# Two score passes as matmul pairs on 64-row halves, with rows of six products kept twice

## The edit

Six of the nine products of parts are kept: query part 0 with key parts 0, 1 and 2, part 1 with 0 and 1, part 2 with 0. That is 48 rows, and with the two rows of the maximum 50, which fit in 64. The query rows are held twice, in partitions 0 to 49 and 64 to 113. The key rows are held once for each half of the keys, the first 512 in the lower partitions and the last 512 in the upper. The two matmuls of a pair use one half of the array's rows each and write to two banks. Key tile numbers become `t + 4n` in place of `2t + n`. All heads' maxima go by a ScalarE copy and two DMAs. The DRAM copies have the rows already repeated. The zero padding and GpSimd's memsets of ones are gone; VectorE sets ones early. ScalarE's queue issues the upper halves of the first key rows and of head 1; the load of the first bias stands after the first key rows on SyncE's queue.

```diff
-            sp.dma_start(qs[0:KC, h % ROWS, :], qsrc).then_inc(s_rl[h % ROWS], 16)
-            sp.dma_start(ks[0:KC, h % ROWS, :], ksrc).then_inc(s_rl[h % ROWS], 16)
+            for n in range(2):
+                rows = slice(n * HALF, n * HALF + KC)
+                sp.dma_start(qs[rows, h % ROWS, :], q_rows[h]).then_inc(s_rl[h % ROWS], 16)
+                sp.dma_start(ks[rows, h % ROWS, :], k_rows[h, :, n * S // 2:(n + 1) * S // 2]).then_inc(s_rl[h % ROWS], 16)
...
+        def load_direct_k(eng, h, m, n):
+            first = n * HALF + ROW0[m]
+            eng.dma_start(ks[first:first + SHARE[m] * HD, h, :],
+                          parts_k[h * HD:(h + 1) * HD, 0:SHARE[m], n * S // 2:(n + 1) * S // 2]).then_inc(s_rl[h], 16)
...
+                for j in range(1, G):
+                    sp.wait_ge(s_p1[j], 1)
+                load_direct_k(sp, 0, 2, 0)
+                sp.wait_ge(s_p2, G)
+                load_direct_k(sp, 0, 1, 0)
+                sp.wait_ge(s_p3, G)
+                load_direct_k(sp, 0, 0, 0)
                 sp.wait_ge(s_bs0, 16 * RB)
                 load_bias(sp, 0)
-                sp.wait_ge(s_p3, G)
                 for m in range(NPART):
-                    load_direct_k(0, m)
-                for m in range(NPART):
-                    load_direct_k(1, m)
-                for m in range(NPART):
-                    load_direct_q(1, m)
+                    load_direct_q(sp, 1, m, 0)
+                    load_direct_k(sp, 1, m, 0)
                 load_bias(sp, 1)
-                sp.dma_start(k_parts.rearrange("h d n t -> (h d) n t"), parts_k[:, :, :]).then_inc(s_pst, 16)
                 for m in range(NPART):
                     store_q(m)
+                    store_k(m)
...
-                    sp.dma_start(qs[MR, h % ROWS, :].rearrange("n (t q) -> n t q", q=P),
-                                 mT[:, h % 2, :]).then_inc(s_mr[h % ROWS], 16)
+                    for n in range(2):
+                        sp.dma_start(qs[n * HALF + KC:n * HALF + KC + MPART, h % ROWS, :].rearrange("n (t q) -> n t q", q=P),
+                                     mT[:, h % 2, :]).then_inc(s_mr[h % ROWS], 16)
...
-                        if not by_copy(h):
-                            load_max(h)
+                        load_max(h)
...
-                    if k == ONES_AT:
-                        pool.wait_ge(s_wl, E)
-                        for i in range(ROWS):
-                            nc.gpsimd.memset(ks[MR, i, :], 1.0).then_inc(s_one, 1)
-                        pool.wait_ge(s_one, ROWS)
...
-                        nc.tensor.matmul(ps[:, n, :], qs[0:KC, h % ROWS, t * P:(t + 1) * P],
-                                         ks[0:KC, h % ROWS, n * 512:(n + 1) * 512],
-                                         start=True, stop=True).then_inc(s_s, 1)
+                        nc.tensor.matmul(ps[:, n, :], qs[n * HALF:n * HALF + KC, h % ROWS, t * P:(t + 1) * P],
+                                         ks[n * HALF:n * HALF + KC, h % ROWS, :], start=True, stop=True,
+                                         tile_position=(n * HALF, 0)).then_inc(s_s, 1)
...
-                        kt = 2 * t + n
-                        nc.tensor.matmul(ps[:, key_bank(k) + n, :], ks[0:MR.stop, h % ROWS, kt * P:(kt + 1) * P],
-                                         qs[0:MR.stop, h % ROWS, :], start=True, stop=True).then_inc(s_t, 1)
+                        rows = slice(n * HALF, n * HALF + KC + MPART)
+                        nc.tensor.matmul(ps[:, key_bank(k) + n, :], ks[rows, h % ROWS, t * P:(t + 1) * P],
+                                         qs[rows, h % ROWS, :], start=True, stop=True,
+                                         tile_position=(n * HALF, 0)).then_inc(s_t, 1)
...
+                for j in range(1, G):
+                    act.wait_ge(s_p1[j], 1)
+                act.wait_ge(s_one, 2)
+                load_direct_k(act, 0, 2, 1)
+                act.wait_ge(s_p2, G)
+                load_direct_k(act, 0, 1, 1)
+                act.wait_ge(s_p3, G)
+                load_direct_k(act, 0, 0, 1)
...
                 tanh(act, 0)
+                for m in range(NPART):
+                    load_direct_q(act, 1, m, 1)
+                    load_direct_k(act, 1, m, 1)
```

More of the change, by code:

```diff
@@ L39, in fused_layer @@
     MPART = 2
-    KC = NPART * NPART * HD
-    RPART = KC // NPART
+    HALF = P // 2
+    SHARE = (3, 2, 1)
+    ROW0 = (0, 3 * HD, 5 * HD)
+    KC = sum(SHARE) * HD
     VC = COL_TILE
@@ L52, in fused_layer @@
     HIGHEST = 3.0e38
-    q_parts = nc.dram_tensor("q_parts", (H, NPART, HD, Q), BF16).ap()
-    k_parts = nc.dram_tensor("k_parts", (H, HD, NPART, S), BF16).ap()
+    q_rows = nc.dram_tensor("q_rows", (H, KC, Q), BF16).ap()
+    k_rows = nc.dram_tensor("k_rows", (H, KC, S), BF16).ap()
     bias_dram = nc.dram_tensor("bias_rel", (HCOL, REL), F32).ap()
@@ L79, in fused_layer @@
         qs = sb("qs", [P, ROWS, Q], BF16)
-        ks = sb("ks", [P, ROWS, S], BF16)
+        ks = sb("ks", [P, ROWS, S // 2], BF16)
         bias = sb("bias", [P, BIAS_BUF, BW])
@@ L136, in fused_layer @@
         s_vz = sem("v_and_ones_step")
-        s_z = sem("key_padding_zeroed")
-        s_zq = sem("query_padding_zeroed")
+        s_one = sem("ones_rows_ready")
         s_stats = sem("stats_done")
@@ L178, in fused_layer, with load_direct_q @@
         s_wl = sem("w1_rest_done")
-        s_one = sem("ones_rows_ready")
         s_rl = [sem(f"rows_loaded{i}") for i in range(ROWS)]
-        MR = slice(3 * COL_TILE, 3 * COL_TILE + MPART)
-        PAD = P // 2
         def rows_count(h):
-            return 32 * (h // ROWS + 1) + (32 * (NPART - 1) if h % ROWS < 2 else 0)
+            return 64 * (h // ROWS + 1) + (64 * (NPART - 1) if h % ROWS < 2 else 0)
         def load_rows(sp, h):
-            qsrc = bass.AP(q_parts.tensor, h * NPART * HD * Q, [[Q, NPART * HD], [0, NPART], [1, Q]])
-            ksrc = bass.AP(k_parts.tensor, h * NPART * HD * S, [[0, NPART], [S, NPART * HD], [1, S]])
-            sp.dma_start(qs[0:KC, h % ROWS, :], qsrc).then_inc(s_rl[h % ROWS], 16)
-            sp.dma_start(ks[0:KC, h % ROWS, :], ksrc).then_inc(s_rl[h % ROWS], 16)
+            for n in range(2):
+                rows = slice(n * HALF, n * HALF + KC)
+                sp.dma_start(qs[rows, h % ROWS, :], q_rows[h]).then_inc(s_rl[h % ROWS], 16)
+                sp.dma_start(ks[rows, h % ROWS, :], k_rows[h, :, n * S // 2:(n + 1) * S // 2]).then_inc(s_rl[h % ROWS], 16)
+        def load_direct_q(eng, h, m, n):
+            first = n * HALF + ROW0[m]
+            eng.dma_start(qs[first:first + SHARE[m] * HD, h, :],
+                          part(0, m)[h * HD:(h + 1) * HD].unsqueeze(1).to_broadcast([HD, SHARE[m], Q])).then_inc(s_rl[h], 16)
+        def load_direct_k(eng, h, m, n):
+            first = n * HALF + ROW0[m]
+            eng.dma_start(ks[first:first + SHARE[m] * HD, h, :],
+                          parts_k[h * HD:(h + 1) * HD, 0:SHARE[m], n * S // 2:(n + 1) * S // 2]).then_inc(s_rl[h], 16)
         def load_bias(sp, h):
@@ L208, in unit_banks @@
             return (2, 3) if u in EARLY_PAIR else (B_GATE, B_UP)
-        def by_copy(h):
-            return h < 2 or h == H - 1
         def max_loads(h):
-            return 16 * sum(not by_copy(i) for i in range(h % ROWS, h + 1, ROWS))
+            return 32 * (h // ROWS + 1)
         def unit_before(u):
@@ L323, in fused_layer @@
         SUM_AT = [b + 1 for b in WEIGHT_AT]
-        ONES_AT = 2
         SPLIT_AT = [None, None, None, None, 0, 0, 1, 2]
@@ L398, in before, with key_tile @@
             return k - 1 if k < FOUR else k - 2
+        def key_tile(t, n):
+            return t + QT * n
         def is_step(k):
@@ L447, in store_bias, with store_k @@
                         sp.dma_start(dst[:, n, :], part_n).then_inc(done, 16)
[L449 to L455, removed]
-                def store_q(m):
-                    sp.dma_start(q_parts.rearrange("h n d t -> n h d t")[m], part(0, m)).then_inc(s_pst, 16)
+                def store_q(m):
+                    dst = bass.AP(q_rows.tensor, (2 * KC + ROW0[m]) * Q,
+                                  [[KC * Q, H - 2], [SHARE[m] * Q, HD], [Q, SHARE[m]], [1, Q]])
+                    src = part(0, m)[2 * HD:P, :].unsqueeze(1).to_broadcast([P - 2 * HD, SHARE[m], Q])
+                    sp.dma_start(dst, src).then_inc(s_pst, 16)
+                def store_k(m):
+                    dst = bass.AP(k_rows.tensor, (2 * KC + ROW0[m]) * S,
+                                  [[KC * S, H - 2], [SHARE[m] * S, HD], [S, SHARE[m]], [1, S]])
+                    sp.dma_start(dst, parts_k[2 * HD:P, 0:SHARE[m], :]).then_inc(s_pst, 16)
                 sp.dma_start(x_own[:, :, :], x_q).then_inc(s_x[0], 16)
@@ L466, in _ @@
                 sp.dma_start(w2s[:, :, :, :], w2T).then_inc(s_w2, 16)
-                sp.wait_ge(s_z, ROWS)
-                sp.wait_ge(s_zq, 1)
+                sp.wait_ge(s_one, 2)
                 sp.wait_ge(s_p1[0], 1)
```

(46 more changed lines are left out.)

## What the kernel has to compute

```python
xn = _layernorm(x)                       # x: (4, 1024, 128) float32
k, v, q = split(xn @ w_in, 3)            # 16 heads of width HD = 8
scores = einsum('bhqd,bhkd->bhqk', q, k) / sqrt(8) + bias[None]   # bias of key - query distance
attn = einsum('bhqk,bhkd->bhqd', softmax(scores), v)
a, g = split(attn @ w_gate + b_gate, 2)
# 8 experts of width 256, the two best by softmax of xn @ router_w.T, each weighted
h = einsum('td,eid->tei', xn, w1); y = h[..., I:] * silu(h[..., :I])
x = x + a * sigmoid(g) + einsum('tei,ehi,te->th', y, w2, combine)
```

## The kernel as it stood

| what | value |
|---|---|
| time, median of 3 runs | 192.48 us (191.67 to 192.99) |
| profiled execution | 192.22 us, its span 190.4 us |
| PE busy | 173.5 us (91%) |
| VectorE (DVE) busy | 165.6 us (87%) |
| ScalarE (ACT) busy | 138.2 us (73%) |
| GpSimd (POOL) busy | 128.2 us (67%) |
| chain that ended last, by engine | PE 65%, DVE 17%, DMA 7%, issue 5%, ACT 3% |
| q1, the queue of SyncE | 20.74 MB, 40.4% of 16 engines |

### One profiled run, no edit

How to read it: one execution, slowest core, us unless ns; L and a number is a source line. 1 busy time by engine, 2 the same in 40 slices (tenths; PEclk the granted TensorE clock), 3 DMA queues, 4 the chain that set the end, 5 groups by cost and what they waited for, 6 DMA issues and landing times.

```text
span 190.4 us, 4824 instructions; the slowest of 8 cores (186.7 to 190.4 us)
## 1 busy us (share of the span) xinstructions
PE 173.5 (91%) x1687; PEld 99.5 (52%) x1687; DVE 165.6 (87%) x458; ACT 138.2 (73%) x212; POOL 128.2 (67%) x141
## 2 busy tenths in 40 slices
PE   3977957998998999999999999999999999988993
PEld 3842744786863444655455456545544444434563
DVE  6696657899899999899989998999999999989823
ACT  4679570322237898879887988888889898998931
POOL 8409029394369968677976888698979989980000
PEclk9999996699999999999999999999999999999999
DMA  5995075839940526151525245251605510000001
GB/s 103 290 278 214 19 196 51 311 115 222 242 142 13 146 76 175 31 176 25 177 41 162 47 155 135 67 156 60 173 32 183 134 70 4 0 4 0 5 0 55
DMA packets 7930, 21.36 MB, mean 112 GB/s; under 512 B 1406, under 2 KB 3458, under 8 KB 7778
## 3 DMA queue, kind: packets, MB, share of 16 engines
q1 hardware_dynamic: 7362, 20.74, 40.4%
q10 hardware_dynamic: 544, 0.31, 0.5%
HBM read 18.95 MB, written 1.64 MB: 108 GB/s over the span
## 4 chain that ended last, share of the span: by engine, by line
PE 65%; DVE 17%; DMA 7%; issue 5%; ACT 3%; SPq 1%; ACTq 0%; DVEq 0%
PE ps L717 14%; PE ps L677 12%; PE ps L702 12%; DVE biased_s L917 9%; PE ps L264 8%; PE ps L203 4%; PE ps L205 4%; PE ps L204 4%; DMA x_keys<-x_k 3%; DVE z L934 3%; DMA ks<-parts_k 2%; PE ps L615 2%; PE ps L759 1%; PE ps L635 1%; DVE weighted L272 1%
## 5 line engine op out<-in xcount | busy, mean ns | idle before, releaser
L591 POOL TENSOR_TENSOR z<-st,bias 128x512 f32<-128x512 f32 x70 | 88.4, 1282 | 16.9 <-ACT st L1055 16.9
L917 DVE CUSTOM_DVE_ANT_0 biased_s<-ps,bias 128x512 f32<-128x512 f32 x128 | 82.7, 685 | 7.1 <-PE ps L677 6.4
L1062 ACT ACTIVATE pT<-z 128x1024 f32<-128x1024 f32 x64 | 67.2, 1059 | 0.3
L1055 ACT COPY st<-ps 128x512 f32<-128x512 f32 x70 | 39.7, 588 | 16.0 <-PE ps L702 14.7
L677 PE MATMUL ps<-ks,qs 72*128 72x512 bf16 x128 | 41.5, 390 | 5.3 <-DMA ks<-parts_k 2.7
L717 PE MATMUL ps<-pT,vu 128*32 128x128 f32 x1024 | 41.0, 278 | 0.9 <-ACT oT L1037 0.9
L934 DVE TENSOR_TENSOR z<-ps,bias 128x512 f32<-128x512 f32 x58 | 38.6, 685 | 1.4 <-PE ps L702 1.2
L702 PE MATMUL ps<-qs,ks 98*128 98x512 bf16 x128 | 38.7, 384 | 0.9 <-DMA qs<-mT 0.7
L717 PEld LDWEIGHTS ps<-pT,vu 128*32 128x32 f32 x1024 | 24.3, 109 | 22.3 <-issue 20.1
L677 PEld LDWEIGHTS ps<-ks,qs 72*128 72x128 bf16 x128 | 11.5, 100 | 20.5 <-DVE negmax L917 11.5
L237 ACT ACTIVATE th<-ps 128x512 f32<-128x512 f32 x16 | 9.5, 595 | 16.9 <-PE ps L205 16.9
(11 more groups left out here) (113 smaller groups left out, 164.5 us busy)
## 6 DMA issues: line engine op xcount, KB each, us to landing
bias<-bias_rel SPq DMA_DIRECT2D x16, 704.0 KB, 6.4
bias<-w1T SPq DMA_DIRECT2D x4, 512.0 KB, 9.9
ks<-k_parts SPq DMA_DIRECT2D x14, 144.0 KB
w2s<-w2T SPq DMA_DIRECT2D x1, 1024.0 KB, 15.0
qs<-q_parts SPq DMA_DIRECT2D x14, 72.0 KB
k_parts<-parts_k SPq DMA_DIRECT2D x1, 768.0 KB, 7.4
q_parts<-parts_q SPq DMA_DIRECT2D x3, 128.0 KB, 7.0
ks<-parts_k SPq DMA_DIRECT2D x6, 48.0 KB
```

The costliest lines, as they stand in the source:

```text
L591: nc.gpsimd.tensor_tensor(z[:, k % Z_BUF, n, :], st[:, at % ST_BUF, :], bias[:, (k // QT) % BIAS_BUF, off:off + Q], ALU.add).then_inc(s_ga, 1)
L917: nc.vector.tensor_tensor_reduce(biased_s[:, n, :], ps[:, n, :], bias[:, h % BIAS_BUF, off:off + 512], -1.0, HIGHEST, ALU.add, ALU.min, ne ...
L1055: nc.scalar.copy(st[:, at % ST_BUF, :], ps[:, key_bank(i // 2) + i % 2, :]).then_inc(s_mvd, 1)
L1062: nc.scalar.activation(pT[:, k % PT_BUF, :, :], z[:, k % Z_BUF, :, :], ACT.Exp).then_inc(s_e, 1)
```

## On the chip

New time over old: 1.055, so slower.

The changed kernel takes 203.0 us (median of 4 runs, 201.88 to 204.43) against 192.7 us before; the ratio is 1.055, 95% interval 1.046 to 1.065. The forecast was 192.9 us with a range to 196.0, so the time lies far outside.

What follows compares the result with a forecast made beforehand. TensorE and VectorE were both taken as nearly full where the paired matmuls act. The sum was 192.5 + 0.7 + 1.5 + 0.8 - 2.6 = 192.9 us, range 189.5 to 196.0.

Steps and rivals of the forecast that it cites:

- 26 us of TensorE time given back: Score matmul pairs: row halves side by side give TensorE back some 0.2 us for each of 128 pairs, 26 us in all.
- The late start: Before the first key scores: 0.7 us from the later first bias and about 1.5 us from late maxima of head 0.
- 0.7 for the first bias: First bias issued after all SyncE key issues, about 25.5 us instead of 23.12; key rows land earlier, first maximum 0.7 us later.
- The bubble in front of the key scores: Head 0's maximum transfers wait behind SyncE's issues, landing near 54.5 us, wanted at 53.1: about 1.5 us before every engine.
- The gain: Whole loop: VectorE keeps its work, its idle time is 2.4 us of 40 and 1.2 of 35; 2 to 3 us gained.
- The maxima of the last head: In the drain: the last head's maxima also travel by transfer, costing about 0.8 us.

## Review

### Why the prediction was wrong

The main cause of the slowdown on the slowest core is TensorE's granted clock, which fell to half once the score matmuls ran in pairs, together with a late start. On core 5 the first key scores came 6.2 us later and the loop took 6.8 us longer; in the mean of the eight cores it was 5.6 and 2.2 us. Against a slowest span of 202.6 us for the changed kernel, running every score matmul over the whole array in turn, without pairs, gave 197.9 us on the slowest core that was not held at a third clock level of 0.81; taking the late first bias and the late first maxima out as well gave 193.0 us. The kernel before had 190.4 us.

- **The clock was taken as given. This is the step that failed.** The forecast counted 26 us of TensorE time given back and never asked what the clock does when the array has less to do; the cost of a lower clock stood at nothing, without a reason. Once two matmuls of 48 or 50 rows run side by side, the score matmuls keep the array at work for 0.39 us a pair instead of 0.60 us. After the expert work, on core 5, the granted clock fell from 1.00 to 0.50 at about 154 us and stayed there for some 25 us, and the loop took 132.8 us instead of 126.0. TensorE was busy 4.97 of 5 us from 145 to 150 us and 4.55 of 5 us from 150 to 155 us, where the fall begins. That the pairs cause it is shown from two sides: with whole-array matmuls in turn the clock was 1.00 from 65 to 185 us on all six cores not held at 0.81, and with the late pairs issued twice it was 1.00 from 140 to 175 us on all eight, where the changed kernel lost it on seven of eight between 140 and 180 us. What it is about the pairs (the rows in use, or matmuls placed on 64 rows) was not separated.
- **The late start was put at 2.2 us (0.7 for the first bias, 1.5 for the maxima); it was 5.6 us.** The first bias has the larger part: the first maximum moved from 28.7 to 32.1 us, 3.4 us. The transfer was issued about 4 us later on core 5 (26.18 against 22.28 us), it had not landed when the first scores were ready, and VectorE stood 3.96 us. The forecast had set earlier key rows against a later bias. With the bias put ahead of the key rows the first maximum still came only at 31.3 us: then the rows land late. Some of that is a wait for zeroed rows which that kernel adds, 0.8 us on core 5.
- **The bubble in front of the key scores was forecast at 1.5 us; it was 2.2 us, and the near size is in part luck.** The reload of head 2 came at 43.6 us (forecast 42), but its transfers and those of the next heads took 0.42 us each to issue, mostly, and not 0.75, so the maxima of head 0 went out at 51.1 us (forecast 52); they landed at 58.1 (forecast 54.5). On four of the eight cores they were issued as soon as ScalarE's copy was done, so SyncE's queue did not hold them there. The load on the DMA engines decides: sent from ScalarE's queue, 1.2 us earlier in the mean, the same 2 KB took 8.48 us on the slowest core, with the engines 100% busy for the first 6 us of it, and the first key scores started no earlier.
- **The gain was put at 2 to 3 us; the most that a core shows is 1.5 us.** That the pair takes 0.39 us instead of 0.60 was right. That VectorE keeps its work and holds the pace was right too: at full clock, core 5 started 56 key matmuls from 80 to 140 us both before and after. The only loop that became shorter is that of core 4, 124.5 against 126.0 us, and it has a fall of the clock of about 3 us in it; what the pairs would give at full clock throughout isn't shown.
- **The maxima of the last head, put at 0.8 us, cost 0.7 us.** With whole-array matmuls and the start costs out, the way from the last query scores to the last key scores took 12.8 us instead of 12.1.
- **The gains do not simply add up on the slowest core.** Taking the late bias and the first maxima transfers out while the pairs stayed gave 199.16, 202.0 and 202.76 us in the executions with no core at 0.81, against 201.88 to 204.43 us for the changed kernel. In the mean of the cores 2.2 us were won (195.8 against 198.0 us), but two cores ran at half clock for 25 us with loops of 133.5 us, and such cores set the time. Whether the earlier start has a part in that or it is chance isn't shown.

What stays open: why the clock falls at another moment in each core and execution (cores of one execution span 191.7 to 202.6 us), why it comes back after 3 us on one core and after 25 us on another, and whether a kernel with pairs would gain if something useful filled the array. Filling with whole-array work beside the pairs wasn't tried; repeating the pairs late in the loop kept the clock there and gave 205.16 us.

### What to carry to other kernels

Packing two short matmuls side by side takes work off the array, and an engine that is nearly full by its busy share can still lose its clock for it; before counting the time freed, ask whether another engine (here VectorE, at 37.5 of 40 us) would turn it into speed at all, and look at the granted clock of every core in stretches of a few microseconds afterwards. A copy inside the core that is replaced by a 2 KB transfer can wait for what the DMA engines have in flight at that moment (6 to 8 us here, against 1.7 to 2.0 without), whichever queue issues it. When the first tiles and the first bias share a queue, count all issues ahead of the last one that the first step needs.

### What the runs showed of the hardware that was not expected

- TensorE can be busy 40.00 of 40 us and be granted half its clock. With 48 to 50 rows of the array in use, one matmul after the other, it stayed at 0.50 (1.2 GHz) from 70 to 270 us on seven cores and the kernel took 303 us; with 112 to 114 rows in use, in the same order and at the same busy share, it had 1.00 (2.4 GHz). The busy share does not tell the two kernels apart; the rows in use, the placing on 64 rows and the scale of the exponent do, and were not separated. The Trainium skill, page "TensorE: Matmul & The Clock Gate", section "What's actually happening", says that the clock is set by how busy the engine has been recently. By the busy time of the profile neither this run nor a fall on core 4 of the changed kernel at 142 to 146 us (busy 1.98 and 2.00 of 2 us, and 1.85 just before) would be expected, when core 5 before kept 1.00 at 1.31 of 2 us; so here the measurement decides.
- A low clock can hold although TensorE is full. At 0.50 the steps become TensorE-bound, TensorE shows 5.00 of 5 us, and on core 5 the clock did not come back for some 25 us. It is no rule: on other cores it came back after 3 to 7 us, and in the kernel with 48 to 50 rows one after the other one core came back at 137 us.
- With whole-array matmuls 10 of 12 executions took 215 us, with cores at a mean granted clock of 0.82 to 0.85 (a level of 0.81 from 50 us on in the profiled one), against 2 of 14 executions of the kernel before, run beside the experiments (212 us). The Trainium skill, page "TensorE: Matmul & The Clock Gate", section "Seeing it yourself", describes such a level, taken by a whole die of four cores when three of them run dense matmuls. Here it came in pairs of cores, in one execution on cores 6 and 7 alone; the measurement decides.
- A transfer of 2 KB took 6 to 8 us between bias loads of 704 KB and 1.7 to 2.0 us later in the loop.
